# Two attention layers with two expert layers: first expert matrices loaded during the first attention's drain, four K/V tiles and one shared tile moved into the second attention

### What does this kernel compute?

```python
x0 = xattn0(layernorm(x), ctx) + x     # 16 heads of 16, key and value from ctx, bias added, softmax
h0 = layernorm(x0)
y0 = clip(h0 + sum over the 2 best of 14 experts: w_e * (gelu(h0 @ w1[e] + b1[e]) @ w2[e] + b2[e]), -100, 100)
x1 = x0 + y0
x2 = xattn1(layernorm(x1), ctx) + x1   # key and value again from ctx, with layer 1's own Wk, Wv
h1 = layernorm(x2)
shared = new_gelu(h1 @ Wfc_s + bfc_s) @ Wproj_s + bproj_s         # every token, 256 -> 1024 -> 256
routed = sum over the 2 best of 8 experts: gate_e * (new_gelu(h1 @ Wfc[e] + bfc[e]) @ Wproj[e] + bproj[e])
out = x2 + shared + routed
```

### What was edited?

The first expert layer's first matrices (`w1`, 14 x 512 KB) get their memory before the first attention begins; that attention's large buffers (`fs`, `amb`, `U`, `E`, `ET` and a staging buffer) lie in this memory. SP loads two experts at a time into a buffer as soon as its last reader is done, at the end of `attention0`; the four loads of the second attention's matrices move to tile 12. `max` and `max_index` of the router run per tile inside `attention0`. The context tiles 14 and 15, still in memory when `attention0` ends, are the first two that `route_and_project` uses; it makes 12 tiles of keys and values instead of 16, with the ranks ahead of the first projection and the inversions behind tiles 5 to 8, and the computation of `expert` (`slot_experts`) behind the tables. The four remaining context tiles are loaded during `experts` of layer 0 and projected at the head of `attention1`; SP stores them between the key loads of tiles 0 and 1. The first tile of the shared expert is computed at the end of `attention1`; `shared_expert` does 15 tiles. In `route_slots` the difference `diff` now stands behind `max_index`.

```diff
@@ attention0, sync
+                if b == 12:
+                    sp.wait_ge(amb_ready, len(LN_GROUPS))
+                    sp.wait_ge(m1_step, 3)
+                    for m in range(4, 8):
+                        load_w(m)
...
+            def load_two(i):
+                load_w1(sp, moe, weights, 2 * i)
+                load_w1(sp, moe, weights, 2 * i + 1)
+
             for half in two:
-                sp.wait_ge(mn_ready[2 * half + 1], B - 1)
-                for m in (4 + 2 * half, 5 + 2 * half):
-                    load_w(m)
-            for b in range(B - 5, B):
-                store_h(b)
+                sp.wait_ge(bias_ready[half], B)
+            load_two(2)
+            for i in two:
+                for half in two:
+                    sp.wait_ge(mn_ready[2 * half + 1], B - 1 + i)
+                load_two(i)
+                store_h(B - 5 + i)
+            store_h(B - 3)
...
+            for g in groups:
+                sp.wait_ge(e_ready[g], B)
+            load_two(3)
+            for g in groups:
+                sp.wait_ge(et_done[g], B)
+            load_two(4)
+            for g in groups:
+                sp.wait_ge(o_done[g], B)
+            load_two(5)
+            store_h(B - 2)
+            sp.wait_ge(w_turned, 8)
+            load_two(6)
+            store_h(B - 1)
@@ attention0, vector
+                if has(b - 5):
+                    best_index(b - 5)
+                if has(b - 4):
+                    best(b - 4)
                 if has(b - 3):
                     logits_out(b - 3)
...
-                if b == B:
+                if b == 3:
                     second_mask()
@@ attention1, sync
             for b in range(B):
                 par = b % 2
+                if b == 1:
+                    for i in range(LATE):
+                        sp.wait_ge(late_kv_ready, i + 1)
+                        sp.dma_start(c["kv"][KV_TILES[B - LATE + i]], late_kv[i]).then_inc(c["kv_stored"][(B - LATE + i) % 2], 16)
@@ attention1, tensor
+            turn_late(0)
+            turn_late(1)
+            for i in range(LATE):
+                project_late(i)
+                if i + 2 < LATE:
+                    turn_late(i + 2)
             for b in range(-1, B + 3):
                 if has(b):
                     scores(b)
+                if b == B:
+                    up_shared(0, 2)
+                if b == B + 1:
+                    up_shared(3, 5)
...
+                if b == B + 2:
+                    down_shared(4, 6)
...
+                if b == B + 1:
+                    up_shared(5, 7)
...
+                if b == B:
+                    up_shared(2, 3)
+                if b == B + 1:
+                    up_shared(7, FC)
+                    down_shared(0, 4)
+                if b == B + 2:
+                    down_shared(6, FC)
@@ attention1, scalar
             act.activation(warm[:], c["mhalf"][:, 0:1], ACT.Exp)
+            late_T_out(0)
+            late_T_out(1)
+            for i in range(LATE):
+                late_out(i)
+                if i + 2 < LATE:
+                    late_T_out(i + 2)
...
+                if b == B + 1:
+                    gelu(3, 5)
                 if has(b - 3):
                     h_out(b - 3)
+                if b == B + 1:
+                    gelu(5, FC)
                 if has(b - 1):
                     et_out(b - 1, 2)
+                if b == B:
+                    gelu(0, 3)
@@ route_and_project, tensor
             turn(0)
             turn(1)
-            for b in range(B):
+            route_ranks(pe, c, moe, r, R, both_ready, ranks_done)
+            for b in range(N):
                 project(b)
-                if b == 0:
-                    route_ranks(pe, c, moe, r, R, both_ready, ranks_done)
...
-                if 9 <= b < 9 + len(place_chunks(r)) // 2:
+                if 5 <= b < 5 + len(place_chunks(r)) // 2:
@@ shared_expert
-    FC, N, S = moe.FC, B, moe.slots
+    FC, N, S, S0 = moe.FC, B - SHARED_EARLY, moe.slots, SHARED_EARLY
```

More of the change, by code:

```diff
@@ L1615, in _ @@
             ctx_out(1)
-            for b in range(B):
+            for b in range(N):
                 kv_out(b)
-                if b + 2 < B:
+                if b + 2 < N:
                     ctx_out(b + 2)
```

227 lines of the change are left out of this document (171 added, 56 removed).

### Where does the old version spend its time?

How to read it: one execution, slowest core, us unless ns; L and a number is a source line. 1 busy time by engine, 2 the same in 40 slices (tenths; PEclk the granted TensorE clock), 3 DMA queues, 4 the chain that set the end, 5 groups by cost and what they waited for, 6 DMA issues and landing times. The chain is left out here.

```text
span 988.0 us, 25475 instructions
## 1 busy us (share of the span) xinstructions
PE 925.1 (94%) x7420; PEld 830.2 (84%) x7421; DVE 512.6 (52%) x2151; ACT 500.4 (51%) x1424; POOL 437.8 (44%) x570
## 2 busy tenths in 40 slices
PE   6999999788999999489999799999999999999996
PEld 4788887677999999367888599998899999999996
DVE  3988887653444344269999553310333433333331
ACT  3877777323434334179999343343443433434432
POOL 6788875103555555436564330000334444444433
PEclk9999999899999999879999799999999999999999
DMA  8875653493222222333321199010111111111110
GB/s 264 251 227 178 212 180 109 136 339 123 69 70 73 70 69 69 95 131 104 88 76 45 61 376 330 18 33 22 38 54 54 51 53 50 50 49 53 53 33 1
DMA packets 98858, 107.62 MB, mean 109 GB/s; under 512 B 9891, under 2 KB 84281, under 8 KB 98523
## 3 DMA queue, kind: packets, MB, share of 16 engines
q1 hardware_dynamic: 88448, 81.02, 25.5%
q0 software_dynamic: 9936, 25.32, 8.5%
q10 hardware_dynamic: 394, 0.31, 0.2%
HBM read 86.94 MB, written 21.50 MB: 110 GB/s over the span
## 5 line engine op out<-in xcount | busy, mean ns | idle before, releaser
L1903 PEld LDWEIGHTS experts_bank<-xT,wp 128*128 128x128 f32 x1968 | 235.7, 194 | 8.4 <-issue 4.3
L1903 PE MATMUL experts_bank<-xT,wp 128*128 128x128 f32 x1968 | 236.4, 277 | 3.8 <-DVE wp L1962 3.8
L1945 ACT ACTIVATE Hn<-experts_bank,vecT 128x128 f32<-128x128 f32 x312 | 114.6, 368 | 167.4 <-PE experts_bank L1903 146.3
L1546 POOL DMA_INDIRECT rows<-token_rows,src x84 | 82.7, 984 | 199.1 <-DVE dst L1541 119.7
L1913 PE MATMUL experts_bank<-w,Hn 128*128 x624 | 142.6, 382 | 0.2 <-issue 0.2
L1962 DVE COPY wp<-w 128x1024 f32 x123 | 90.0, 733 | 96.0 <-PE experts_bank L1903 95.1
L1913 PEld LDWEIGHTS experts_bank<-w,Hn 128*128 128x128 f32 x624 | 115.5, 190 | 15.8 <-issue 0.4
L1945 ACT ACTIVATE hid<-experts_bank,vecT 128x128 f32<-128x128 f32 x180 | 66.2, 368 | 101.4 <-PE experts_bank L1903 91.8
L1913 PE MATMUL experts_bank<-w,hid 128*128 x360 | 85.0, 379 | 0.0
L1127 ACT ACTIVATE E<-U,mn 128x128 f32<-128x128 f32 x256 | 79.6, 391 | 3.2 <-DVE mn L1194 3.2
L1856 POOL DMA_INDIRECT out_dram<-yb,dst x39 | 41.1, 1055 | 90.1 <-DVE yb L1985 90.1
(11 more groups left out here) (266 smaller groups left out, 1556.7 us busy)
## 6 DMA issues: line engine op xcount, KB each, us to landing
fs<-in_fside_Bx16xSxS_dram SPq DMA_DIRECT2D x32, 512.0 KB, 4.6
w<-in_L_ffn_w_dram SPq DMA_DIRECT2D x28, 512.0 KB, 5.4
w<-in_L_ffn_Wfc_dram SPq DMA_DIRECT2D x8, 1024.0 KB, 13.8
w<-in_L_ffn_Wproj_dram SPq DMA_DIRECT2D x8, 1024.0 KB, 12.6
ctx<-in_ctx_dram SPq DMA_DIRECT2D x32, 128.0 KB, 5.2
token_rows<-Hn SPq DMA_DIRECT2D x32, 128.0 KB, 3.0
keys_values<-WT SPq DMA_DIRECT2D x16, 256.0 KB, 3.9
y<-token_outputs SPq DMA_DIRECT2D x16, 256.0 KB, 3.1
```

Of the source, the lines that this page charges most:

```text
L1546: pool.indirect_dma_start(out=weights["rows"][:, n % 2], out_offset=None, in_=c["hn"], in_offset=bass.IndirectOffsetOnAxis(ap=routing["src ...
L1903: last = pe.matmul(HB[f % 4][:, 0:P], piece[:, i, (f % CF) * P:(f % CF + 1) * P], xT[par][:, i], start=(i == 0), stop=(i == DC - 1))
L1945: act.activation(hid[par][:, f], HB[f % 4][:, 0:P], moe.act, bias=bias).then_inc(hid_ready, 1)
```

### How long did it take before?

| what | value |
|---|---|
| median of three runs | 990.82 us |
| the profiled execution's own time | 990.0 us |
| its span, first to last instruction | 988.0 us |
| PE busy over the span | 925.1 us (94%) |
| DVE, ACT, POOL busy | 512.6, 500.4, 437.8 us |
| mean granted TensorE clock | 0.974 of full speed |

### What was expected?

PE bounds the kernel, full in the steady attention loop, with holes at the seams. Terms -12.2 + 0.3 - 0.7 + 0 - 6.0 = -18.6 us take 990.0 to 971.4, stated as 971.6; own range 968 to 975.5, overall 965.5 to 979.5.

### Faster or slower?

The edit saved 1.6% of the run time.

The changed kernel takes 975.27 us (median of 4 runs, 973.27 to 979.78) against 990.33 us for the kernel before (4 runs): a ratio of 0.9844, 95% interval 0.9816 to 0.9871, so 15 us or 1.6% faster. The forecast was 971.6 us; some 3 us of the gain did not come. The profiled execution took 974.42 us, span 972.5.

A forecast was written before the change was run, and what follows sets the result against it.

The forecast's parts named there:

- Route stage, -12.2: From the last logits to the first inversion: fewer tiles ahead of it and earlier ranks save 12.2 us.
- SP falls behind: Rival, first attention's end: fourteen loads fill SP's queue and delay its last store and the barrier by 4 us; chance 0.02.
- First attention, +0.3: First attention's loop: the router pair costs DVE 0.31 us a tile, mostly covered by its free time; +0.3 us.
- The rival of +5: First attention pays for the router pair in full, +5 us instead of +0.3; chance 0.12.
- Head of the second attention, -0.7: Four late tiles free PE 2.5 us later, but the full clock then gives back 3.3 us; -0.7 us taken.
- Drain, 0: Second attention's end: the shared tile fits into PE's 5.3 us of idling, so no change.
- the rival falls: Rival at the second attention's drain: the shared tile's pieces delay the last tile's steps, +6 us; chance 0.10.
- a clock that gives more: Rival: full clock through drain, barrier, shared stage's start and in the route stage, some 5 us better; chance 0.05.
- Shared stage, -6.0: Shared stage: one tile less saves 7.24 us, a stall before the fifth up group gives back 1.2.
- Their rival, twice the price: Rival: a table change between Exp and Gelu costs twice what the row shows, 1.28 us more; chance 0.04.
- stay at half the clock: Rival, second attention's head: late tiles run at half the clock, block ends 6.7 us later, +7 us; chance 0.11.
- the low clock settle in the loop: Rival, second attention's loop: each tile at 1.2 GHz costs 7 us, giving 986 or 993 us; chance 0.06.

The follow-up runs named there:

- w1_in_route: Changed kernel with the experts' first matrices loaded during the route stage again, about one load ahead of each tile: 982.64 us, ratio 0.9927.
- late_in_hole: Changed kernel with the fourth late tile's projections moved into PE's 2.00 us wait behind the second attention's first scores: 973.06 us, ratio 0.9803.
- gelu_first: Changed kernel with ACT's router Exp and its two table loads moved behind the Gelus of the first two shared-stage tiles: 974.98 us, ratio 0.9829.
- shared_back: Changed kernel with the first shared tile back in the shared stage, 16 tiles there: 982.0 us, ratio 0.9914.
- tail_full: Changed kernel with 38 unread PE transposes behind PE's last products of the first expert stage: 976.27 us, ratio 0.9845.

### Why was the prediction nearly right?

- *Route stage, -12.2.* From the last logits to the first inversion it was 31.17 us before (212.90 - 181.73) and is 18.77 now (201.10 - 182.33): -12.40. Six tiles of 1.98 us behind ranks at 186.48, as worked out. The parts' worth was not split rightly, however: taken back alone, the pair costs 3.9 us up to the inversion, where 1.9 was expected, and the loads 6.9 up to the experts' first products, where nothing was. The prediction read its 1.98 us between the third and the fourth tile; the eight tiles from the third to the inversion took 2.52 us each before (20.17 in all), because contexts came late. That the new stage would not wait for contexts was thus taken for granted. It came true through the early loads and the two tiles already in memory, of which the prediction asked only whether SP falls behind; that the total fits is in part luck.
- *First attention, +0.3.* Last logits at 182.33 instead of 181.73, +0.6, but the 0.6 are there at the fifth scores already (55.28 against 54.67), where executions differ by more; the steady tiles are as before to 0.01 us (105.89 us for eleven). The rival of +5 falls, and so does SP's: the route stage begins at 184.24 us with the early loads and without (w1_in_route).
- *Head of the second attention, -0.7: this step failed.* It was +2.1. That the late tiles free PE too late, and that the clock is then up at the first scores, held; that it stays up did not. PE was free 11.96 us after the barrier instead of 11.0, because the block took 10.14 us from its first key products (400.11 to 410.25) where 9.1 were estimated: about one and a half tiles ran at the low clock, and the 1.6 us set aside for that were too few. That is 0.9 us. Of the 3.3 us that the full clock was to give back by the second scores, it gave 0.95 before the first scores and 0.94 in them, so 1.4 are missing: the clock dropped again around the 2.00 us wait for the exponentials. Another 0.7 were lost up to the third scores, since before the clock came up during the second scores and now only behind them. The step that failed is "PE has then worked for nine microseconds, and the stretch [...] should have the full clock". The wait was in the trace of before at the same place, 1.75 us long, but at the low clock, where it could cost nothing more. The runs with the wait filled show it to be the cause of 1.1 to 1.8 us; late_in_hole, which also shortens the block, gains 3.12. The size of +2.1 is one execution's: with the same code w1_in_route had +0.3 (28.57), gelu_first +1.4 (29.72), the others +2.1 or +2.2; none had -0.7.
- *Drain, 0.* +0.28 in the trace, 0.48 by shared_back. The idle 5.3 us took the tile in; the rival falls, and so does the one of a clock that gives more: at the shared stage's head it was at 0.50 again (the 16 products of 555.42 take 3.42 us).
- *Shared stage, -6.0.* -6.09, and for the reason given: gelu_first takes the stall away by moving the Exp that waits for `diff`, and shared_back shows that it stays without the new table load and with all 16 tiles. No run moved `diff` alone.
- *The table loads.* Their rival, twice the price, falls. The second load starts 0.01 us after the Exp ends (558.24), and the next activation 0.01 us after the load (559.53). So the rows show 1.28 us a change and no time for running empty. The Trainium skill, page "ScalarE: Activation LUTs", section "What ACT_TABLE_LOAD costs", adds about 1380 ns of draining to each change of set. That is not seen here, and the measurement decides.
- *The two rivals at the head.* The block did not stay at half the clock: its third and fourth tiles ran at the full one. Nor did the low clock settle in the loop: from the third scores on the tiles are as long as before (101.25 us against 101.21). The reason given for that rival, a PE that is partly idle, was near to what cost the time; but it was a wait inside the loop's first tile and not the late block. The +7 of the first of the two doesn't follow from its own terms: a block that ends 6.7 us later than 421.1 gives +6.0 with the full clock behind it.

### What carries over to other kernels?

Work that is moved into an idle stretch is paid at the clock of that stretch: here the first products behind most barriers, and those behind a 2.00 us wait in the first tile, took up to twice their time, though not in every execution equally long. A wait of PE that costs nothing at the low clock can cost something once the clock is up, so look for useful work to put into it: a late tile's projections, moved there from the block ahead, gained 3.1 us in the trace. A part of a change that is priced at nothing may be what another part needs; take each back singly before calling it useless, and ask of a step that you read from the rows whether it holds for the whole stretch. And where executions differ by 3 us, cut the traces at the same events, and see first how far the same stretch differs among traces in which nobody touched it: 1.3 us at the shared stage's head could be told from such traces, 0.9 us at the second attention's head could not.

### What did the hardware show that was not expected?

- Around a wait of 2.00 us with PE at 1.00 the clock fell to 0.50, in the changed kernel from about 415.7 to 422.5 us. In three of the seven traces with this wait empty (w1_in_route, tail_full, gelu_first) it still stood at 1.00 when the wait ended, and fell up to some 2.5 us later. How long the low clock lasts behind the same seam differs too: 11.92 us to the first down products in most traces, 14.01 in one and 14.84 in another (tail_full). The Trainium skill, page "TensorE: Matmul & The Clock Gate", section "What's actually happening", says that the number of slow products at a kernel's start varies from run to run. These traces show the like at seams inside a kernel.
- Transposes that nobody reads, 0.11 us each, bring some 5 us in the traces and 4.4 between the medians (969.65 to 965.23), net of the 0.9 us of one barrier that they delay and of 0.5 us in the drain. Five of them, at the route stage, ran at the low clock and brought nothing.
- Some of VectorE's small operations take longer at the shared stage's head, where GpSimd adds a bias from 555.15 us on for 11.12 us, than at the route stage's, where it does not: the cast of the indices takes 0.74 us at 557.90 and 0.18 at 184.35 in the same trace, with the same shape, while `diff` takes 0.19 us in both places. It was not tried whether the one is the cause of the other.
